# Gate logits of a mixture of experts with the gate's matrix as TensorE's weights, in two halves on four column strips

### What does this kernel compute?

```python
# x: (8, 512, 256), that is 4096 tokens of 256 channels, float32
z = rotate(filter(x))                    # a gate and two quaternion products: linear in x, a 256x256 matrix here
h = z @ W_in + b_in                      # 256 -> 256; the kernel folds both into one matrix "weff"
logits = h @ W_gate + b_gate             # 8 experts
probs = softmax(logits)
topv, topi = top_k(probs, 2); topv /= topv.sum(-1, keepdims=True)
mid = relu(h @ W1[e] + b1[e])            # 256 -> 1024, only for a token's two experts e
eout = mid @ W2[e] + b2[e]               # 1024 -> 256
out = x + (sum over the two of topv * eout) @ W_out + b_out
```

### What does the change do?

The gate's matrix, 8 columns wide and padded with zeros to 32, becomes the stationary side. Sixteen products of 512 tokens each give the logits transposed, four groups of 512 tokens on four strips of 32 output partitions; ScalarE copies a half to SBUF and four TensorE transposes bring it back to tokens on partitions. The choice is made in two halves of 16 tiles in place of four groups. All z pairs now come after the logits, save that the first one comes between the second half and its transposes. The rank product, the row products and the first norms move to other places among the z pairs. In the expert stage the rows of tiles 0 and 1 are gathered and split ahead, the next expert's table and norms move, and its weight pieces are made in tiles 1 and 2 of four in place of 2 and 3.

```diff
-    AHEAD = 8
-    ZE = 5
-    LG = 4
+    LG = 2
+    LQ4 = 4
...
-        wg = sb("wg", [P, KD, E], f32)
+        wg = sb("wg", [P, KD, P // LQ4], f32)
...
+            g.memset(wg[:], 0.0)
...
             gather(0)
-
+            gather(1)
             pool.wait_ge(s_ho, 1)
             table(0)
-            gather(1)
             for a in range(NTILE):
                 if a + 2 < NTILE:
                     pool.wait_ge(s_tp, a + 1)
                     gather(a + 2)
+                if a % GT == 2 and a // GT + 1 < E:
+                    table(a // GT + 1)
                 if a:
                     scatter(a - 1)
-                j = a // GT + 1
-                if j < E and a % GT == 1:
-                    table(j)
...
-            for i in range(AHEAD):
+            def copy_logits(g):
+                act.wait_ge(s_lgp, g + 1)
+                s.activation(lgt[:, g], LB[g][:], ACT.Copy).then_inc(s_lgc, 1)
+
+            for i in range(NP // 2):
                 copy_xt(i)
...
+            copy_logits(0)
+            for i in range(NP // 2, NP):
+                copy_xt(i)
+            exp(0)
+            copy_logits(1)
+            z_out(0)
+            exp(1)
+            for i in range(1, NP):
                 z_out(i)
                 z_squares(i - 1)
-                if i == 9:
+                if i == 6:
                     w1_squares(0)
-                if i == 11:
+                if i == 8:
                     w2_squares(0)
+                if i >= 12:
+                    piece(0, i - 12)
             z_squares(NP - 1)
-            for i in range(4):
-                piece(0, i)
...
-                    if a % GT >= 2:
+                    if 0 < a % GT < 3:
                         for i in range(2):
-                            piece(j + 1, 2 * (a % GT - 2) + i)
+                            piece(j + 1, 2 * (a % GT - 1) + i)
...
-                dve.wait_ge(s_lgp, LT // 2 * (g + 1))
-                link(v.tensor_tensor(lg[:, t], LB[g % 2][:, 0:LT * E].rearrange("p (t e) -> p t e", e=E), bc(bg[:].unsqueeze(1), T3), ALU.add))
+                dve.wait_ge(s_lgt, g + 1)
+                link(v.tensor_tensor(lg[:, t].rearrange("p (q b) e -> p q b e", q=LQ4),
+                                     LB[g][:].rearrange("p (b q e) -> p q b e", b=LT // LQ4, q=LQ4)[:, :, :, 0:E],
+                                     bc(bg[:].unsqueeze(1).unsqueeze(1), [P, LQ4, LT // LQ4, E]), ALU.add))
...
+            for i in range(3):
+                piece(0, i)
             dve.wait_ge(s_zsq, NP)
             v.tensor_reduce(zmax[:, 0:1], zss[:], AX.X, ALU.max).then_inc(s_zn, 1)
+            piece(0, 3)
...
             dve.wait_ge(s_ho, 1)
-            for i in range(4):
-                piece(0, i)
...
-            def logits_pair(i):
-
-                pe.wait_ge(s_xt, i + 1)
-                g = 2 * i // LT
-                if g >= 2:
-                    pe.wait_ge(s_ml, g - 1)
-                for t in range(2):
-                    for k in range(KD):
-                        last = mm(LB[g % 2][:, (2 * i + t) % LT * E:((2 * i + t) % LT + 1) * E], xt_sb[:, i, t, k, :],
-                                  wg[:, k, :], start=(k == 0), stop=(k == KD - 1))
+            def logits_half(g):
+
+                pe.wait_ge(s_xt, (g + 1) * NP // 2)
+                for k in range(KD):
+                    for q in range(LQ4):
+                        t = g * LT + q * (LT // LQ4)
+                        last = mm(LB[g][q * (P // LQ4):(q + 1) * (P // LQ4), :], wg[:, k, :],
+                                  xt_t[:, t:t + LT // LQ4, k, :], start=(k == 0), stop=(k == KD - 1))
                 last.then_inc(s_lgp, 1)
+
+            def logits_t(g):
+
+                pe.wait_ge(s_lgc, g + 1)
+                for b in range(LT // LQ4):
+                    last = tr(LB[g][:, b * P:(b + 1) * P], lgt[:, g, b * P:(b + 1) * P], ident[:])
+                last.then_inc(s_lgt, 1)
...
-            for i in range(NP):
-                if i + AHEAD < NP:
-                    x_pair(i + AHEAD)
-                logits_pair(i)
-                if i % 3 == 2:
-                    z_pair(i // 3)
-
-            for i in range(ZE, NP):
+            logits_half(0)
+            for i in range(8, 12):
+                x_pair(i)
+            logits_t(0)
+            for i in range(12, NP):
+                x_pair(i)
+            logits_half(1)
+            z_pair(0)
+            logits_t(1)
+            for i in range(1, NP):
                 z_pair(i)
-                if i == 6:
+                if i == 2:
                     pe.wait_ge(s_m, LG)
                     m_et = m16[:].rearrange("p e t -> p (e t)")
                     mm(TB[0][:, 0:E * NT], before[:], m_et, start=True, stop=True)
                     mm(TB[0][:, E * NT:2 * E * NT], ones16[:], m_et, start=True, stop=True).then_inc(s_rank, 1)
-                if i == 12:
+                if i == 9:
                     rows_of_slots(0)
+                if i == 10:
                     norms(0, TB[1][:, 0:2])
-            rows_of_slots(1)
+                if i == 11:
+                    rows_of_slots(1)
...
-                first_layer(a, par, expert(a))
-                if t == 1 and (not isinstance(a, int) or g + 1 < E):
-                    norms(g + 1, XB[par][:, 0:2])
-                if t == 2 and (not isinstance(a, int) or g + 1 < E):
+                split = not isinstance(a, int) or g + 1 < E
+                first_layer(a, par, expert(a), g + 1 if t == 1 and split else None)
+                if t == 2 and split:
                     pe.wait_ge(s_s, g + 2)
...
             rows_t(0, 0, 1)
+            rows_t(1, 1, 1)
```

More of the change, by code:

```diff
@@ L116, in moe_program @@
         xt_sb = cut2(0, NT * D, "p (i t k c) -> p i t k c", t=2, k=KD, c=P)
+        xt_t = cut2(0, NT * D, "p (t k c) -> p t k c", k=KD, c=P)
+        lgt = cut2(12256, LG * 4 * P, "p (g c) -> p g c", g=LG)
         TE = NT * E
@@ L216, in moe_program @@
         s_xt = sem("xt_copied")
-        s_lgp = sem("logits_product")
+        s_lgp, s_lgc, s_lgt = sem("logits_product"), sem("logits_copied"), sem("logits_transposed")
         s_zpr, s_zc, s_zsq = sem("z_product"), sem("z_copied"), sem("z_squared")
@@ L547, in tile @@
                     m.then_inc(s_mf, 1)
-                if a < NTILE - 1:
+                if 0 < a < NTILE - 1:
                     rows_high(a + 1, 1 - par)
@@ L553, in tile @@
                         w2_squares(j + 1)
-                    if a % GT >= 2:
+                    if 0 < a % GT < 3:
                         for i in range(2):
-                            piece(j + 1, 2 * (a % GT - 2) + i)
+                            piece(j + 1, 2 * (a % GT - 1) + i)
             rows_high(0, 0)
+            rows_high(1, 1)
             for a in range(NTILE):
@@ L674, in _ @@
             dve.wait_ge(s_wgp, 1)
-            v.tensor_copy(wg[:].rearrange("p k e -> p (k e)"), bank[7][:, 128:128 + KD * E])
+            v.tensor_copy(wg[:, :, 0:E], bank[7][:, 128:128 + KD * E].rearrange("p (k e) -> p k e", k=KD))
             v.tensor_copy(sqo[:, 1:1 + E], bank[7][:, 256:256 + E])
@@ L818, in tile @@
                                     ALU.subtract).then_inc(s_mq, 1)
-                if a < NTILE - 1:
+                    if b == 2 and a % GT == 1 and j + 1 < E:
+                        powers(j + 1, XB[par][:, 0:2])
+                if 0 < a < NTILE - 1:
                     rows_low(a + 1, 1 - par)
[L821 to L826, removed]
+                if 0 < a % GT < 3 and j + 1 < E:
+                    for i in range(2):
+                        piece(j + 1, 2 * (a % GT - 1) + i)
                 if a:
@@ L831, in _ @@
             rows_low(0, 0)
+            rows_low(1, 1)
             dve.wait_ge(s_tab, 1)
@@ L985, in w2_at, with first_layer @@
                 return w2s[:, bass.ds(e, 1), l, c, :].rearrange("p e f -> p (e f)")
-            def first_layer(a, par, e):
+            def first_layer(a, par, e, rank=None):
                 pe.wait_ge(s_xl, a + 1)
@@ L1000, in first_layer @@
                     last.then_inc(s_mp, 1)
+                    if b == 1 and rank is not None:
+                        norms(rank, XB[par][:, 0:2])
             def second_layer(a, par, e):
@@ L1022, in tile @@
                     pe.wait_ge(s_wl, g * 4 + 4)
-                first_layer(a, par, expert(a))
-                if t == 1 and (not isinstance(a, int) or g + 1 < E):
-                    norms(g + 1, XB[par][:, 0:2])
-                if t == 2 and (not isinstance(a, int) or g + 1 < E):
+                split = not isinstance(a, int) or g + 1 < E
+                first_layer(a, par, expert(a), g + 1 if t == 1 and split else None)
+                if t == 2 and split:
                     pe.wait_ge(s_s, g + 2)
-                if not isinstance(a, int) or a < NTILE - 1:
+                if not isinstance(a, int) or 0 < a < NTILE - 1:
                     rows_t(a + 1, 1 - par, g * (GT // 2) + ((t + 1) // 2 + 1))
```

### What does the profiler show before the change?

How to read it: one execution, slowest core, us unless ns; L and a number is a source line. 1 busy time by engine, 2 the same in 40 slices (tenths; PEclk the granted TensorE clock), 3 DMA queues, 4 the chain that set the end, 5 groups by cost and what they waited for, 6 DMA issues and landing times.

```text
span 617.0 us, 14423 instructions
## 1 busy us (share of the span) xinstructions
PE 562.1 (91%) x4546; PEld 489.7 (79%) x4547; DVE 358.9 (58%) x722; ACT 300.6 (49%) x534; POOL 247.9 (40%) x290
## 2 busy tenths in 40 slices
PE   2999986699999999999999999999999999991977
PEld 1888765488898898898897898988989989880765
DVE  5224494548557558568467567566645556443754
ACT  1232365456646546556655654755535444322453
POOL 3000123708247247356355455455424334128600
PEclk9765898789999999999999999999999999995999
DMA  5401162503413313313314314311111112076585
GB/s 163 157 17 35 68 231 81 193 15 121 124 44 125 116 51 120 111 52 119 119 44 119 120 43 136 111 34 61 55 41 53 53 44 57 22 250 246 177 283 186
DMA packets 40360, 64.70 MB, mean 105 GB/s; under 512 B 5944, under 2 KB 28157, under 8 KB 40317
## 3 DMA queue, kind: packets, MB, share of 16 engines
q1 hardware_dynamic: 31548, 39.51, 19.3%
q0 software_dynamic: 8768, 24.65, 12.6%
HBM read 45.53 MB, written 18.61 MB: 104 GB/s over the span
## 4 chain that ended last, share of the span: by engine, by line
PE 66%; issue 9%; DMA 9%; POOL 8%; DVE 4%; SPq 2%; ACT 1%; POOLq 0%; DVEq 0%; ACTq 0%
PE bank L1011 27%; PE bank L996 8%; PE bank L998 8%; PE bank L997 8%; PE bank L899 5%; DMA region<-z_by_token,src 3%; PE bank L888 3%; PE bank L1044 2%; DMA w1s<-y_by_choice 2%; PE bank L977 2%; POOL y_by_choice L427 2%; POOL region L420 2%; DMA b2b<-in_L_ffn_b 2%; PE bank L876 1%; DVE w1s L850 1%
## 5 line engine op out<-in xcount | busy, mean ns | idle before, releaser
L544 ACT ACTIVATE region<-bank,b1p,cbits 128x256 f32<-128x256 f32 x312 | 158.9, 560 | 195.7 <-PE bank L998 165.0
L1011 PE MATMUL bank<-w2s,region 128*128 x1872 | 210.6, 273 | 1.2 <-issue 0.8
L1011 PEld LDWEIGHTS bank<-w2s,region 128*128 128x128 f16 x1872 | 182.6, 98 | 23.5 <-issue 2.8
L996 PE MATMUL bank<-region,w1s 128*128 128x256 f16 x624 | 172.0, 276 | 5.6 <-DVE region L794 4.9
L997 PE MATMUL bank<-region,w1s 128*128 128x256 f16 x624 | 171.8, 275 | 0.0
L998 PE MATMUL bank<-region,w1s 128*128 128x256 f16 x624 | 171.7, 275 | 0.0
L427 POOL DMA_INDIRECT y_by_choice<-region,dst x78 | 84.1, 1079 | 212.4 <-DVE region L805 198.1
L815 DVE CAST region<-region 128x512 f16<-128x512 f32 x156 | 66.8, 428 | 81.8 <-ACT region L544 77.7
L817 DVE TENSOR_TENSOR region<-region 128x512 f16<-128x512 f32 x156 | 108.0, 693 | 5.4
L420 POOL DMA_INDIRECT region<-z_by_token,src x78 | 78.0, 1000 | 26.3 <-issue 22.4
L805 DVE SCALAR_TENSOR_TENSOR region<-bank,cbits,b2b 128x256 f32<-128x256 f32 x78 | 34.2, 479 | 82.5 <-PE bank L1011 82.5
(11 more groups left out here) (190 smaller groups left out, 502.8 us busy)
## 6 DMA issues: line engine op xcount, KB each, us to landing
region<-in_L_ffn_W SPq DMA_DIRECT2D x16, 1024.0 KB, 4.8
w1s<-y_by_choice SPq DMA_DIRECT2D x16, 512.0 KB, 4.4
w1s<-in_x SPq DMA_DIRECT2D x8, 512.0 KB, 8.5
z_by_token<-w1s POOLq DMA_DIRECT2D x16, 256.0 KB, 2.6
w1s<-in_x SPq DMA_DIRECT2D x4, 1024.0 KB, 9.4
out<-w1s SPq DMA_DIRECT2D x16, 256.0 KB, 2.4
region<-z_by_token,src POOLq DMA_INDIRECT x78, 2.8
y_by_choice<-region,dst POOLq DMA_INDIRECT x78, 2.7
```

Source lines behind the costliest of these rows:

```text
L544: m = s.activation(midf[:, b, c * TS:(c + 1) * TS], FB[b][:, c * TS:(c + 1) * TS], ACT.Relu, bias=b1p[:, bass.ds(r, 1), f:f + 1].rearrange ...
L996: mm(o, w, xs[:, par, 0, k, :], start=(k == 0), stop=False)
L1011: last = mm(YB[par][:, h * D:(h + 1) * D], mids[:, par, l, b, c * TS + h * P:c * TS + (h + 1) * P], w2_at(e, w, f), start=(f == 0 and l == ...
```

### How long did it take before?

| | before |
|---|---|
| time, median of 3 runs | 619.56 us (612.44 to 623.23) |
| the profiled execution | 618.77 us |
| span of the profile | 617.0 us |
| TensorE matmul busy | 562.1 us (91%) |
| TensorE weight load busy | 489.7 us (79%) |
| VectorE busy | 358.9 us (58%) |
| ScalarE busy | 300.6 us (49%) |
| GpSimd busy | 247.9 us (40%) |
| chain that ended last | TensorE 66%, issue 9%, DMA 9%, GpSimd 8%, VectorE 4% |

### Faster or slower?

New time over old: 0.958, so faster.

| | before | after |
|---|---|---|
| time, median (10 runs each) | 617.82 us (610.78 to 623.23) | 590.31 us (588.04 to 591.84) |
| the profiled execution | 618.77 us | 588.17 us |
| span of the profile | 617.0 us | 586.4 us |
| TensorE matmul busy | 562.1 us | 534.8 us |
| mean granted clock of TensorE | 0.945 | 0.968 |

The medians are 27.5 us apart. Three of the ten runs of before (620.46 to 623.23 us) count as slow ones, and the ratio to the kernel before, 0.958 with an interval of 0.954 to 0.962, is formed of the fast runs alone, whose means are 26.0 us apart.

The account below looks back on a forecast made before the run. The prediction took TensorE to bound the kernel up to the rank product. Gains of 16 (earlier first gather), 3 (expert stage start) and 2 (moves among tiles), plus a little for strips, made about 22 us: 597 us, range 584 to 609.

Parts of the forecast that it names:

- That TensorE bounds the front, and that what it saves there reaches the end: Up to the rank product TensorE, always busy, bounds the kernel; that product moves from 73.7 to about 50 us.
- The price of the products: Logits before the rank product: 16 products of 0.96 us, 15.4 us in sequence or 3.8 side by side, against 20.5.
- The case in which they can't run side by side: Strips in sequence, clock at half: logits 31 us, rank product at 76, time about 625; slower overall had chance 0.03.
- The clock: Up to the rank product, the many small logits products seem to hold the granted clock largely at half.
- What goes back: Behind the rank product, z pairs and row products take about 34 us, was 26.6; first gather some 16 us earlier.
- The start of the expert stage: Before the first expert matmul: weight pieces done ahead and tile 1 gathered before the table gain about 3 us.
- The moves among an expert's tiles: In the expert stage: moving the table and pieces among tiles gives 1 or 2 us, TensorE being nearly always busy.
- The sum of 22 us: Whole kernel: 16 + 3 + 2 us, with a little for strips running side by side, about 22 us gained.

### Why was the prediction right?

The measured 590.3 us lies within 584 to 609, 7 us below the 597 that was named.

**The main cause.** The time fell by 27.5 us (617.8 to 590.3), mainly because the logits' products no longer hold up TensorE, which bounds the kernel up to the expert stage. With only these products put back in their old form (64 of 8 columns on 128x128 weights) in the new kernel, it took 613.6 us, 23.3 more. Of these, 10.9 are due to the four strips (601.2 us with the same 512-column products each filling the array) and 12.4 to the long products themselves. The second cause is the new place of the next expert's table and weight pieces: with these moves alone undone it took 601.1 us, 10.8 more. The two add up to more than the gain. The new order ahead of the expert stage costs a little by itself: with the old products it opened that stage 2.7 us later than the kernel before. And the two profiles lie 30.6 us apart where the medians lie 27.5.

**That TensorE bounds the front, and that what it saves there reaches the end.** Right. With the array filled in place of four strips, the first gathered rows were transposed 10.8 us later and the whole kernel took 10.9 us longer.

**The price of the products.** The prediction left open whether the four strips run one behind another (15.4 us) or side by side (3.8 us), and its sum gave the second only "a little". They run side by side: eight products of 512 columns took 1.92 us at full clock on four strips, 7.13 us when each filled the array. With the first half at half clock both halves cost 5.6 us, and the rank product came at 43.4 us, where "about 50" was said. This is also what the Trainium skill states in "TensorEngine Tiling (Array Packing)", Key Properties: different tiles of the array can load weights and multiply in parallel. 7.13 over 1.92 is 3.7, of the factor of up to 4 that the table of that page's section Theoretical Speedup has for a dimension of at most 32. The case in which they can't run side by side took 601.2 us, far from the 625 that was named for it with the clock at half throughout, since the clock rose some 3 us into the products.

**The clock.** The prediction said that the many small products seem to cost the clock as well. They do: in the kernel with the old products in the new order, the first 32 of them took 13.79 us at a granted clock of 0.50, the 1.2 GHz level, although TensorE was busy all the while. The second 32 began at full clock, and it fell to 0.50 between 48 and 50 us in the midst of them, with TensorE busy; they took 11.28 us, at 0.63 on average. Products of 512 columns at the same place, behind the same gap and from half clock too, had it back at about 28 us, some 3 us after their start. In the kernel before, at 0.69 over the 41 us up to the rank product, the z products mixed in among the small ones took 0.40 us for a record (56 in 22.4 us) where after takes 0.25 (128 in 31.9). "TensorE: Matmul & The Clock Gate" of the Trainium skill lets the clock follow how busy TensorE has been (Part 1). A stretch that is 100% busy in the records and stays at half for 13.8 us does not agree with that, if busy is what the records show.

**What goes back.** Right in kind, and in size for the z pairs. The rank product came 30.0 us earlier and the first expert matmul 20.5, so 9.5 us went back. The stretch from the rank product to the end of the z pairs grew by 7.3 us (34.2 for 26.9), where 7.4 had been forecast (34 for 26.6). The other 2 were not foreseen. The prediction took the last z for what the first gather needs; before, that gather waited for VectorE's list of rows (104.63 us), and only after does it wait for the last store of z, which took 4.55 us to land while expert weights were being loaded (DMA engines 0.78 busy from 80 to 85 us). It came 20.7 us earlier, at 83.93, where 16 was forecast.

**The start of the expert stage.** The prediction forecast 3 us for weight pieces of VectorE done ahead and tile 1 gathered before the table. From the first gather to the first expert matmul nothing was gained: 7.5 us before, 7.8 after. The pieces did stand last there before (4.6 us, up to 110.8), but their place was taken by the gather and the transposes of tile 1, which now come ahead of the first matmul too; no run put the pieces back alone. Tile 1 gathered and split ahead pays within the stage: two kernels with the new front that differ only in that have stages of 426.7 and 423.7 us, 3.0 apart.

**The moves among an expert's tiles.** This is the term that was mis-sized: 1 to 2 us were forecast "since TensorE is nearly always busy there", and undoing them cost 10.5 us of stage. From 130 us on TensorE was idle in the kernel before for 5.7 us in all (0.9 of 30 us and 4.8 of 373), a small share, and still three times the forecast; after, from 110 us on, it is never idle. The busy time of the stage fell too, from 413.5 to 409.6 us, though the work is the same and the granted clock was full in both from 130 us on; why is open. With the moves undone in the new kernel the 10.5 us were 5.5 of idle time and 5.0 of slower work. Undone by itself, the table's place brought six waits of 10.8 us in all, three of them followed by some 4 us at half clock, and 607.3 us; the norms, powers and pieces by themselves only 592.9. The reason could be read before: GpSimd made the table between a scatter and the next gather, 139.5 to 146.5 us in the first such tile, and that gather was the one waited for.

The sum of 22 us thus fell short through two misses of the same sign: ahead of the expert stage the profiles have 20.5 where 16 was said, and in it 10.9 where 5 was (3 for its start, 2 for the moves). The range was wide enough for both.

### What carries over to other kernels?

Make the small matrix the weights: put it on strips of 32 columns and stream the long side past all four. Judge it by the clock of the whole stretch and not by its own products alone, since neighbours can get quicker too: here the products themselves gave 19.5 us and their neighbours most of the other 4. On an engine that issues gathers, nothing should stand between the moment a gather may go and its issue; 7 us of small operations there are worth more than their share of idle time says. Price a move in a stage of near-full occupancy by the waits that it removes and the slower work that can follow one, and count how often they recur.

### What was not expected of the hardware?

GpSimd's small operations on the same shapes vary: the step with `cbits` on 128x3 values took 244 to 1069 ns, with a median of 1067, in the kernel with the old places, and 242 to 252 ns, eight times, after. These are the entries of that line, of after and of the kernel with only the moves among an expert's tiles undone (ns, least, median, most):

```profile
L413 POOL TENSOR_SCALAR cbits<-cbits x8: 242/247/252, 91.7 to 387.9; 128x3 int32<-128x3 int32 x8
```

```profile
L413 POOL TENSOR_SCALAR cbits<-cbits x8: 244/1067/1069, 93.1 to 395.9; 128x3 int32<-128x3 int32 x8
```

The timelines show what the long ones ran beside. First after, then the kernel with these moves undone:

```profile
165.13 2.47 DVE L669 SCALAR_TENSOR_TENSOR w2s<-region,s,w2s 128x1024 f16<-128x1024 f32 x2
165.22 2.47 POOL L408 TENSOR_SCALAR kk<-kk,hbr 128x1 f32<-128x1 f32 x1
```

```profile
166.89 2.47 DVE L669 SCALAR_TENSOR_TENSOR w1s<-region,s,w1s 128x1024 f16<-128x1024 f32 x2
...
167.20 1.06 POOL L413 TENSOR_SCALAR cbits<-cbits 128x3 int32<-128x3 int32 x1
168.45 0.97 POOL L415 TENSOR_TENSOR b1p<-bT,cbits 128x8 f32<-128x8 f32 x1 [0.18 <-POOL cbits L413]
```

L669 is VectorE's weight pieces, two instructions (x2) in 2.47 us. In after, GpSimd's operation on 128x1 values ends with them, at 167.69. In the other kernel one operation ends at 168.26, about when the first instruction does, and the next at 169.42, with the second. So after has its long operations too, in other lines. It looks as if a small operation of GpSimd waits out the piece beside it, which is a part of what a table costs there; no run took the pieces away to prove it.

The clock stayed at exactly 0.50 for 13.8 us of unbroken TensorE work and fell from full to half in the midst of such work, and it rose within the first 8.50 us when half of the logits were made by eight products of 512 columns on the full array.
